# Two-layer block of recurrence, ternary feed-forward, retention and factor mix: the down stage and the norm behind it in another order

## Chip, cores and metric

One Trainium2 chip (trn2), all 8 of its cores. Each core runs the same program on its own data, with no exchange between them. The metric is the device time of the slowest core in microseconds, as the median of several runs.

## The reference

The input `x` is 4 sequences of 256 positions by 256 features, fp32. Four sublayers follow, each with `x = layernorm(x + sublayer(x))`:

```python
# 1  recurrent block with its own feed-forward
xn    = rmsnorm(x, norm1_w)
left  = gelu(xn @ left_W + left_b)
right = rg_lru(causal_depthwise_conv(xn @ right_W + right_b, conv_w, conv_b), ...)   # a scan over positions
x1    = left * right @ out_W + out_b + x
x1n   = rmsnorm(x1, norm2_w)
mlp   = gelu(x1n @ up1_W + up1_b) * (x1n @ up2_W + up2_b) @ down_W + down_b            # 256 -> 768 -> 256
return mlp + x1
# 2  feed-forward with ternary weights (256 -> 1024 -> 256)
scale = mean(|W|) + 1e-8;  wq = clip(round(W / scale), -1, 1) * scale                  # for W_up, W_gate, W_down
return (silu(x @ wu) * (x @ wg)) @ wd
# 3  retention with 16 heads, rotary tables, decay mask, group norm, gate, W_O
# 4  mixed = sum over 8 factors of x @ factors[r], / sqrt(8), + bias
```

So the first norm of the layer is taken of x0 + x1 + mlp, where x0 is the input.

## The kernel before

Each core owns 128 positions of one sequence (OWN) and computes the 128 positions ahead of them (PAST) beside them as far as the recurrence and retention need them; for the first half of a sequence PAST is masked out by a `carry` of 0. Activations lie with positions on the 128 partitions, or turned by TensorE (features on the partitions, 2 chunks of 128) where they are to be multiplied. Every fp32 operand of the large products is split in a high part (rounded to fp32r, `x_hi`, `hidden_hi`, `w_up_hi`, `w_down_hi`) and a low part (`x_lo`, `hidden_lo`, ...), and a product is hi by hi, lo by hi and hi by lo. ACT mostly makes the high parts, DVE the low parts. One line, L333, issues most matmuls (`add`), L339 the transposes (`turn`).

The program is written out by hand for each engine, in one block: the order of the calls in the source is the order in each engine's queue, and an engine stands at its first unfulfilled wait. Semaphores tie the engines together. PSUM banks go round: `FILLS` lists every filling in the order in which TensorE completes it (`filled` counts them), `homes()` gives each a bank in rotation among 7, and a bank opens again once its last reader has counted up `drained`. `CONTINUES` says that `down0` and `down1` go on in the banks of `out0` and `out1` (x1 still lies there), which are held out of the rotation until then. `warm_up(n)` issues n matmuls into a bank that nobody reads.

The stages that the change touches, in the order of time:

- *Recurrent stage.* DVE computes the convolution of both halves (L934, L937), TensorE the gates, ACT sigmoid, tanh, square root and the gelu of `left`. DVE then has for each half `one_tanh` (L947) and its reciprocal (L949), later the scan (L962) and `lru_h` (L967). GpSimd multiplies `i_x` (L1242) and makes `decay` (L1244).
- *x1 and its norm.* The out product, the sum of squares on ACT, a power -0.5 on GpSimd (`power`), `x1n` on DVE, the two transposes `x1T0`, `x1T1` and their rounding `x_hi`/`x_lo`. `scale_sum(n)` adds ACT's sums of absolute values (`absum`, L702) of the n-th ternary weight over the partitions, and `scale_of(n)` on DVE makes the scale of it; `ternary_round` (DVE, L1025) and `ternary_sign` (ACT, L769) each treat one half of a ternary weight.
- *Up stage.* For j = 0, 1, 2 the products `up1_j` and `up2_j` (256 features each), first j = 0 and 1, then j = 2. ACT has `gelu(j)` (L775), DVE the product with up2, `up_product(j)` (L1047), ACT and DVE the parts `hid_hi(j)` (L764) and `hid_lo(j)` (L1018). `down_weights_lo` (L1039) makes the low part of `down_W`.
- *Down stage.* TensorE adds `x0b` = x0 + down_b (by the identity) to both banks, then computes for PAST pieces j = 0, 1, the low weights, and piece 2, then the same for OWN. GpSimd has made `x0b` in the up stage (`plus`, L1170), from the row `down_b` of the tile `wide_rows`.
- *Norm x2.* `moments` (statistics L893, aggregate L895) and `layer_norm` (L905) on DVE, with `power` (L1184, L1190) on GpSimd between them, `x2T0`, `x2T1`, rounding. Then the ternary feed-forward: 64 matmuls of up and gate (`fup_j`, `fgate_j`, j = 0 to 3), SiLU on ACT (L803), the product on DVE (L1087), parts, and the down product of OWN ahead of most of PAST's.

GpSimd also sums the 8 factors by DMAs that accumulate in SBUF, one after another (`add_factor`, L1203). SP issues all weight transfers at the start, and they land in the order of issue.

## Time and profile before

| | |
|---|---|
| median of 3 runs | 86.6 us (86.53 to 88.05) |
| the profiled execution, its own time | 87.06 us |
| its span, slowest core (core 2) | 85.3 us |
| spans of the cores | 83.2 (cores 0, 4), 84.8 to 85.3 (the others) |
| busy share of the span: PE, DVE, ACT, POOL | 85%, 65%, 62%, 32% |
| chain that ended last: PE, DVE, DMA, ACT, POOL | 66%, 13%, 7%, 6%, 2% |

The span runs from the first to the last instruction of the slowest core; the execution's own time has the start and the end of the launch in it too. PE is TensorE, POOL is GpSimd, ACT is ScalarE, DVE is VectorE. Busy shares are means over stages with different limits. The chain is the work that ended last, followed back from its end.

### The profile page before, as it was taken

To read this page: it belongs to the slowest core of one execution; us is meant where nothing else is said; L and a number is where in the kernel's file an instruction comes from. 1 tells how busy PE (TensorE), PEld (TensorE's weight loads), DVE (VectorE), ACT (ScalarE), POOL (GpSimd) and SP (SyncE) were. 2 spreads that over 40 slices of the span, in tenths; PEclk is the share of its full clock that TensorE was granted. 3 is DMA by queue.
4 is the path that set the end of the run, shared out by engine and by line. 5 is a ranking of instruction groups with operands and counts; after the bars stand their busy time and mean duration, and the time that the engine had idled before them with its cause. 6 is when DMAs were issued, how large, how long until landed. Compare 5 with 4: busy or idle time off the path is not lost.

```text
span 85.3 us, 1440 instructions; the slowest of 8 cores (83.2 to 85.3 us)
## 1 busy us (share of the span) xinstructions
PE 72.7 (85%) x498; PEld 61.4 (72%) x498; DVE 55.0 (65%) x126; ACT 52.6 (62%) x106; POOL 26.9 (32%) x54
## 2 busy tenths in 40 slices
PE   4996997999997799998897799999799995899700
PEld 3735986977765699996795599999585784787500
DVE  0050579799877999968963579995848439440170
ACT  4690239899988984877984489961361882332310
POOL 6174220373038218004037604040660581200000
PEclk9999999999999999999999999999999999999985
DMA  1969999999999999942500080806208071000001
GB/s 16 176 192 286 307 347 326 307 362 331 303 316 338 350 315 338 264 73 27 96 8 0 0 122 1 115 8 93 37 0 118 5 95 32 0 8 0 0 0 62
DMA packets 3689, 12.31 MB, mean 144 GB/s; under 512 B 417, under 2 KB 930, under 8 KB 3170
## 3 DMA queue, kind: packets, MB, share of 16 engines
q1 hardware_dynamic: 2450, 10.04, 37.8%
q0 software_dynamic: 1088, 2.10, 15.8%
q10 hardware_dynamic: 144, 0.08, 0.3%
q8 instruction: 4, 0.07, 0.3%
q14 instruction: 3, 0.02, 0.1%
HBM read 12.08 MB, written 0.13 MB: 143 GB/s over the span
## 4 chain that ended last, share of the span: by engine, by line
PE 66%; DVE 13%; DMA 7%; ACT 6%; issue 4%; POOL 2%; SPq 1%; DVEq 0%; POOLq 0%
PE bank L333 56%; DMA w_right<-weights_in 7%; PE unread L350 5%; PE bank L339 3%; DVE w_up_lo L973 2%; DVE probs L1130 2%; DVE conv L937 2%; POOL rs_power L1190 2%; ACT hidden_hi L764 1%; DVE hidden L1047 1%; SPq L300 1%; DVE x_lo L1014 1%; ACT right L709 1%; DVE conv L934 1%; ACT act_out L775 1%
## 5 line engine op out<-in xcount | busy, mean ns | idle before, releaser
L350 PE MATMUL unread<-ones 128*128 128x256 f32 x36 | 12.0, 472 | 1.1 <-POOL ones L1173 1.1
L1203 POOL DMA_DIRECT2D factors<-weights_in x7 | 6.2, 893 | 15.6 <-DMA factors<-weights_in 15.6
L350 PEld LDWEIGHTS unread<-ones 128*128 128x128 f32 x36 | 8.2, 245 | 2.3 <-POOL ones L1173 1.1
L333 PE MATMUL bank<-w_qkvg,x3T 128*128 128x256 f32 (+1 forms) x20 | 5.9, 426 | 0.6 <-ACT x3T L821 0.6
L1018 DVE TENSOR_TENSOR hidden_lo<-hidden,hidden_hi 128x512 fp32r<-128x512 f32 x7 | 4.8, 686 | 1.1 <-ACT hidden_hi L764 0.9
L764 ACT ACTIVATE hidden_hi<-hidden 128x512 fp32r<-128x512 f32 x7 | 4.4, 628 | 1.5 <-DVE hidden L1047 0.7
L333 PE MATMUL bank<-conv,w_gates 128*128 128x128 f32 x32 | 4.0, 279 | 0.7 <-DVE conv L937 0.7
L1190 POOL TENSOR_TENSOR rs_power<-ssq,neg_half 128x1 f32<-128x1 f32 x4 | 2.4, 607 | 6.9 <-ACT squares_out L693 6.9
L333 PEld LDWEIGHTS bank<-w_qkvg,x3T 128*128 128x128 f32 x20 | 3.5, 190 | 1.5 <-issue 1.3
L333 PEld LDWEIGHTS bank<-conv,w_gates 128*128 128x128 f32 x32 | 3.7, 191 | 1.1 <-issue 0.9
L333 PE MATMUL bank<-x_hi,w_up_hi 128*128 128x256 f32 x24 | 3.9, 297 | 0.6 <-ACT x_hi L760 0.4
L973 DVE TENSOR_TENSOR w_up_lo<-w_up_raw,w_up_hi 128x768 fp32r<-128x768 f32 x3 | 4.0, 1348 | 0.0
L333 PEld LDWEIGHTS bank<-x0T,w_right 128*128 128x128 f32 x16 | 2.8, 260 | 1.5 <-DMA w_right<-weights_in 1.4
L333 PEld LDWEIGHTS bank<-x_hi,w_up_hi 128*128 128x128 f32 x24 | 3.1, 188 | 1.1 <-DVE x_lo L1014 0.5
L775 ACT ACTIVATE act_out<-bank,early 128x256 f32<-128x256 f32 x6 | 2.5, 470 | 2.1 <-PE bank L333 2.0
L333 PE MATMUL bank<-x0T,w_right 128*128 128x128 f32 x16 | 3.1, 358 | 0.7 <-DMA w_right<-weights_in 0.7
L949 DVE RECIPROCAL w_rec<-one_tanh 128x256 f32<-128x256 f32 x2 | 3.5, 1753 | 0.1
L1130 DVE TENSOR_TENSOR probs<-bank,tables 128x512 f32<-128x512 f32 x4 | 2.6, 683 | 1.5 <-PE bank L333 1.5
L1087 DVE SCALAR_TENSOR_TENSOR hidden<-bank,qc,act_out 128x512 f32<-128x512 f32 x4 | 3.0, 751 | 0.8 <-ACT act_out L803 0.6
L1184 POOL TENSOR_SCALAR var_eps<-mv 128x1 f32<-128x1 f32 x4 | 0.9, 228 | 8.1 <-DVE mv L895 8.1
L937 DVE SCALAR_TENSOR_TENSOR conv<-right,early,conv 128x128 f32<-128x128 f32 x12 | 3.3, 343 | 0.0
L913 DVE TENSOR_SCALAR x1n<-x,rs_power 128x256 f32<-128x256 f32 x2 | 0.7, 359 | 3.9 <-POOL rs_power L1190 3.9
(205 smaller groups left out, 207.1 us busy)
## 6 DMA issues: line engine op xcount, KB each, us to landing
factors<-weights_in POOLq DMA_DIRECT2D x8, 256.0 KB, 4.3
w_up_raw<-weights_in SPq DMA_DIRECT2D x2, 768.0 KB, 10.2
ffn_up_raw<-weights_in SPq DMA_DIRECT2D x1, 1024.0 KB, 15.7
ffn_gate_raw<-weights_in SPq DMA_DIRECT2D x1, 1024.0 KB, 18.9
w_qkvg<-weights_in SPq DMA_DIRECT2D x1, 1024.0 KB, 22.6
ffn_down_raw<-weights_in SPq DMA_DIRECT2D x1, 1024.0 KB, 25.2
tables<-tables_in SPq DMA_DIRECT2D x1, 838.0 KB, 27.1
w_down_raw<-weights_in SPq DMA_DIRECT2D x1, 768.0 KB, 20.4
```

Of the source, the lines that this page charges most:

```text
L333: return mm(out, stationary, moving, start=start, stop=stop, skip_group_check=True)
L350: mm(unread[:, 0:S], ones[:, 0:P], ones[:, :], start=True, stop=True)
L764: A(hid_h[:, 2 * j:2 * j + 2, :], hid[:, j % 2], ACT.Copy).then_inc(hid_h_ready, 1)
L775: last = A(act_out[:, j % 2, m, :], bank(f"up1_{j}")[:, m * S:(m + 1) * S], ACT.Gelu, bias=v("up1_b", 2 * j + m))
L937: STT(out=dst, in0=tap, scalar=w, in1=dst, op0=ALU.mult, op1=ALU.add)\
L949: V.reciprocal(w_rec[:, h], one_tanh[:, h]).then_inc(rec_ready, 1)
L973: TT(w_up_l[:, k, cols], w_up_raw[:, k, cols], w_up_h[:, k, cols].bitcast(fp32), ALU.subtract).then_inc(up_lo_dve, 1)
L1018: TT(hid_l[:, 2 * j:2 * j + 2, :], hid[:, j % 2], hid_h[:, 2 * j:2 * j + 2, :].bitcast(fp32), ALU.subtract).then_inc(hid_l_ready, 1)
L1087: drains(STT(out=hid[:, j % 2], in0=chunks(bank(f"fgate_{j}")[:, :]), scalar=qc[:, :], in1=act_out[:, j % 2], op0=ALU.mult, op1=ALU.mult), ...
L1130: drains(TT(probs[:, j, :].rearrange("p (g s) -> p g s", s=P), bank(f"scores{j}")[:, :].rearrange("p (g s) -> p g s", s=P), table("causal" ...
L1190: TT(rs_power[:, i:i + 1], base, neg_half[:, :], ALU.pow).then_inc(powers_ready, 1)
L1203: e.dma_start(factors[:, :], w_dram[:, at:at + 2 * D], accum_op=ALU.add).then_inc(loaded["factors"], 16)
```

## The change

On all engines the work between the up stage and the ternary feed-forward is put in another order:

- `down_b` goes to the end of the wide rows in DRAM and is loaded by a DMA of its own, ahead of the up weights, into the tile `x5_sum`, which is otherwise used only at the end. `wide_rows` keeps the other four rows.
- GpSimd adds x0 and `down_b` in the recurrent stage, after both halves of the convolution, and no longer in the up stage, where it had waited for DVE's last `up_lo`.
- TensorE adds `x0b` to each `down` bank behind the transpose `x1T` of that half. `scale_sum(0)` goes behind the first pass of the first up group, `scale_sum(2)` behind the transposes of x2.
- The down product: pieces 0 and 1 of PAST and OWN, the low weights of both, then piece 2 of PAST and of OWN. The bank of `absum2` comes later in the rotation, and the `out` banks are held until `x2T1`.
- ACT: the first `absum` of `ffn_down` ahead of the first gelu, `hid_hi` of j = 1 ahead of `gelu(2)`, the second `absum` behind the last `hid_hi`, the SiLU's table ahead of the first sign, and one sign between the two roundings of x2 instead of one ahead of each and one between.
- DVE: both parts of `down_weights_lo` ahead of the first product, `scale_of(1)` behind the last product, both statistics ahead of both norms, and the second roundings of `ffn_up` and `ffn_gate` with `scale_of(2)` behind the low parts of x2.
- SP: `ffn_down` is loaded ahead of `w_qkvg`.

```diff
--- before.py
+++ after.py
@@ -42,7 +42,8 @@
 EARLY, N_EARLY = spread((("ident", P), ("norm1_w", 2), ("conv_w", 8), ("conv_b", 2), ("a_param", 2), ("right_b", 2),
                          ("left_b", 2), ("ga_b", 2), ("gx_b", 2), ("up1_b", 6), ("up2_b", 6), ("carry", 1)))
 ROWS = {name: n for n, name in enumerate(("out_b",))}
-WIDE_ROWS = {name: n for n, name in enumerate(("norm2_w", "down_b", "gn_w", "gn_b", "f_b"))}
+WIDE_ROWS = {name: n for n, name in enumerate(("norm2_w", "gn_w", "gn_b", "f_b", "down_b"))}
+WIDE_KEPT = 4
 WEIGHTS, N_WEIGHTS = spread((
     ("right", 2 * D), ("left", 2 * D), ("gates", 4 * D), ("out", 2 * D), ("up0", 2 * F), ("up1", 2 * F),
     ("down", 6 * D), ("ffn_up", 2 * E), ("ffn_gate", 2 * E), ("ffn_down", 2 * E), ("qkvg", 8 * D), ("o", 2 * D),
@@ -55,7 +56,7 @@
 
 
 FILLS = ["xT0", "right0", "xT1", "right1", "ga0", "gx0", "ga1", "gx1", "left", "out0", "out1", "x1T0", "x1T1"]
-FILLS += ["absum0", "up1_0", "up2_0", "up1_1", "up2_1", "absum1", "up1_2", "up2_2", "down0", "absum2", "down1", "x2T0", "x2T1"]
+FILLS += ["absum0", "up1_0", "up2_0", "up1_1", "up2_1", "absum1", "up1_2", "up2_2", "down0", "down1", "x2T0", "x2T1", "absum2"]
 FILLS += [f"{name}_{j}" for j in range(EJ) for name in ("fup", "fgate")]
 FILLS += ["fdown1", "fdown0", "x3T1", "q", "k", "x3T0", "vg", "qT", "k_past", "kT", "v_past",
           "scores0", "scores1", "scores2", "scores3", "state", "y0", "y1", "ysum", "yT", "gate_bT", "y_nT", "oT", "usum", "f"]
@@ -63,6 +64,7 @@
 WARM = {"start": 4, "xT0": 1, "xT1": 2, "conv0": 1, "conv1": 0, "scan": 3, "x1": 3, "x2": 3, "x2T": 0, "x3": 1}
 NUMBER = {name: n for n, name in enumerate(FILLS)}
 CONTINUES = {"down0": "out0", "down1": "out1"}
+HELD_TO = "x2T1"
 AHEAD = {"fup_0": ("fdown0", "fdown1")}
 
 
@@ -91,7 +93,7 @@
             take(name, free())
         if name in CONTINUES.values():
             held.add(home[name][0])
-        if name in (list(CONTINUES)[-1], AHEAD["fup_0"][0]):
+        if name in (HELD_TO, AHEAD["fup_0"][0]):
             held.clear()
     return home
 
@@ -134,7 +136,7 @@
         tables = sb("tables", [P, N_TABLES])
         ones = sb("ones", [P, S])
         rows = sb("rows", [1, len(ROWS) * D])
-        wide_rows = sb("wide_rows", [P, len(WIDE_ROWS), D])
+        wide_rows = sb("wide_rows", [P, WIDE_KEPT, D])
         eps_ln, neg_half, neg_magic = sb("eps_ln", [P, 1]), sb("neg_half", [P, 1]), sb("neg_magic", [P, 1])
         scratch = sb("scratch", [P, 4])
         ssq, root, rstd, rs_power = sb("ssq", [P, 2, NH]), sb("root", [P, 2]), sb("rstd", [P, 2]), sb("rs_power", [P, 8])
@@ -229,7 +231,7 @@
         up_hi, up_lo_pool, up_lo_dve = [sem(f"up{k}_hi") for k in range(NC)], sem("up_lo_pool"), sem("up_lo_dve")
         down_hi, down_lo = sem("down_hi"), sem("down_lo")
 
-        x0b_ready = sem("x0b_ready")
+        down_b_loaded, x0b_ready = sem("down_b_loaded"), sem("x0b_ready")
         absums_ready, scale_step, scales_ready = sem("absums_ready"), sem("scale_step"), sem("scales_ready")
         qc_ready, rounded = sem("qc_ready"), [sem(f"{name}_rounded") for name in TERNARY]
         ternary_ready = up_ternary, gate_ternary, down_ternary = [sem(f"{name}_ternary_ready") for name in TERNARY]
@@ -301,16 +303,18 @@
             load(w_right[:, :, :], "right")
             load(w_left[:, :, :], "left")
             load(w_gates[:, :, :, :], "gates")
+            at = WIDE_ROWS["down_b"] * D
+            e.dma_start(x5_sum[:, :], wide_dram[:, at:at + D]).then_inc(down_b_loaded, 16)
             for k in range(NC):
                 load(w_up_raw[:, k, :], f"up{k}")
             load(w_out[:, :, :], "out")
             e.dma_start(rows[:, :], row_dram).then_inc(rows_loaded, 16)
-            e.dma_start(wide_rows[:, :, :], wide_dram).then_inc(wide_loaded, 16)
+            e.dma_start(wide_rows[:, :, :], wide_dram[:, 0:WIDE_KEPT * D]).then_inc(wide_loaded, 16)
             load(raw_ffn["ffn_up"][:, :, :], "ffn_up")
             load(raw_ffn["ffn_gate"][:, :, :], "ffn_gate")
             load(w_down_raw[:, :, :], "down")
+            load(raw_ffn["ffn_down"][:, :, :], "ffn_down")
             load(w_qkvg[:, :, :], "qkvg")
-            load(raw_ffn["ffn_down"][:, :, :], "ffn_down")
             e.dma_start(tables[:, :], table_dram).then_inc(tables_loaded, 16)
             load(w_o[:, :, :], "o")
 
@@ -428,7 +432,8 @@
             for h in range(NH):
                 wait_drained(pe, f"out{h}")
                 turn(f"x1T{h}", x1n[:, h])
-            scale_sum(0)
+                pe.wait_ge(x0b_ready, 1)
+                add(open_bank(f"down{h}")[:, 0:D], ident, x0b[:, h])
 
 
             pe.wait_ge(xh_ready, 2)
@@ -447,6 +452,7 @@
                         keys.append((j, n, open_bank(f"{name}_{j}")))
                         both_passes(keys[-1][-1], up_part(w_up_h, j, n), xh, start=True)
                 if 0 in group:
+                    scale_sum(0)
                     wait_drained(pe, "x1T1")
                 for j, n, out in keys:
                     both_passes(out, up_part(w_up_h, j, n), xl)
@@ -500,15 +506,11 @@
                     for h in order:
                         for j in range(pieces - 1):
                             piece(j, (h,))
+                    for h in order:
                         lo_products(h)
+                    for h in order:
                         piece(pieces - 1, (h,)).then_inc(filled, 1)
-                        if h == first:
-                            scale_sum(2)
-
-
-            pe.wait_ge(x0b_ready, 1)
-            for h in range(NH):
-                add(open_bank(f"down{h}")[:, 0:D], ident, x0b[:, h])
+
             hidden_product("down", (PAST, OWN), FJ, 0, w_down_h, w_down_l)
 
             warm_up(WARM["x2"])
@@ -516,6 +518,7 @@
                 wait_drained(pe, f"down{h}")
                 turn(f"x2T{h}", x2[:, h])
                 add(open_bank(f"fdown{h}")[:, 0:D], ident, x2[:, h], start=True)
+            scale_sum(2)
             warm_up(WARM["x2T"])
 
             pe.wait_ge(xh_ready, 4)
@@ -782,20 +785,20 @@
             absum(3, 1, 1)
             e.wait_ge(loaded["down"], 16)
             A(w_down_h[:, :, :], w_down_raw[:, :, :], ACT.Copy).then_inc(down_hi, 1)
+            absum(4, 2, 0)
             gelu(0)
             gelu(1)
             hid_hi("up2_0", 0)
-            absum(4, 2, 0)
+            hid_hi("up2_1", 1)
             gelu(2)
-            hid_hi("up2_1", 1)
+            hid_hi("up2_2", 2)
             absum(5, 2, 1)
-            hid_hi("up2_2", 2)
+            A(scratch[:, 2:3], eps_ln[:, :], ACT.Silu)
             ternary_sign(0, 0)
-            A(scratch[:, 2:3], eps_ln[:, :], ACT.Silu)
+            x_hi("x2T0", 0)
             ternary_sign(1, 0)
-            x_hi("x2T0", 0)
+            x_hi("x2T1", 1)
             ternary_sign(0, 1)
-            x_hi("x2T1", 1)
             ternary_sign(1, 1)
             e.wait_ge(scales_ready, 1)
             for j in range(EJ):
@@ -1056,23 +1059,23 @@
             ternary_round(0, 0)
             e.wait_ge(down_hi, 1)
             down_weights_lo(0)
+            down_weights_lo(1)
             up_product(0)
-            down_weights_lo(1)
+            up_product(1)
             hid_lo(0, 0)
-            up_product(1)
-            scale_of(1)
             hid_lo(1, 1)
             up_product(2)
-            ternary_round(0, 1)
+            scale_of(1)
             hid_lo(2, 2)
             ternary_round(1, 0)
             moments("down0", "x2_0")
+            moments("down1", "x2_1")
+            drains(layer_norm(x2[:, PAST], "down0", "x2_0"), "down0")
+            drains(layer_norm(x2[:, OWN], "down1", "x2_1"), "down1")
+            x_lo("x2T0", PAST, NH + 1)
+            x_lo("x2T1", OWN, NH + 2)
+            ternary_round(0, 1)
             scale_of(2)
-            drains(layer_norm(x2[:, PAST], "down0", "x2_0"), "down0")
-            moments("down1", "x2_1")
-            x_lo("x2T0", PAST, NH + 1)
-            drains(layer_norm(x2[:, OWN], "down1", "x2_1"), "down1")
-            x_lo("x2T1", OWN, NH + 2)
             ternary_round(1, 1)
             for part in range(PARTS):
                 ternary_round(2, part)
@@ -1235,6 +1238,9 @@
             e.wait_ge(pad_ready, 1)
             TS(right[:, OWN, :, 0:3], right[:, PAST, :, P:P + 3], carry, None, ALU.mult).then_inc(pad_ready, 1)
             add_factor(0)
+            e.wait_ge(conv_ready, NC * NH)
+            e.wait_ge(down_b_loaded, 16)
+            plus(x0b[:, :, :], x0[:, :, :], x5_sum[:, None, :].to_broadcast([P, NH, D])).then_inc(x0b_ready, 1)
 
             for h in range(NH):
                 e.wait_ge(conv_ready, NC * (h + 1))
@@ -1250,11 +1256,6 @@
             e.wait_ge(up_hi[1], 1)
             TT(w_up_l[:, 1, F:2 * F], w_up_raw[:, 1, F:2 * F], w_up_h[:, 1, F:2 * F].bitcast(fp32), ALU.subtract)\
                 .then_inc(up_lo_pool, 1)
-            e.wait_ge(up_lo_dve, 3)
-            e.wait_ge(wide_loaded, 16)
-            plus(x0b[:, :, :], x0[:, :, :], wide_rows[:, WIDE_ROWS["down_b"], :][:, None, :].to_broadcast([P, NH, D]))\
-                .then_inc(x0b_ready, 1)
-
             add_factor(1)
             add_factor(2)
             power("x2_0")
@@ -1333,7 +1334,7 @@
              for has_past in range(2)]
     row = a["L0_attn_out_b"][None, :]
     wide_rows = np.concatenate([wide(a[f"L{n}"]) for n in (
-        "0_attn_norm2_w", "0_attn_down_b", "1_attn_gn_weight", "1_attn_gn_bias", "1_ffn_bias")], axis=1)
+        "0_attn_norm2_w", "1_attn_gn_weight", "1_attn_gn_bias", "1_ffn_bias", "0_attn_down_b")], axis=1)
     ups = np.concatenate([a["L0_attn_up1_W"], a["L0_attn_up2_W"]], axis=1)
     qkvg = np.concatenate([heads(a["L1_attn_W_Q"]), heads(a["L1_attn_W_K"]), heads(a["L1_attn_W_V"]),
                            a["L1_attn_W_G"]], axis=1)
```

## Rows read from the trace of the kernel before

**Rows 1.** Chain of waits on core 2: start us, us, engine, tile, line, count
```profile
29.47 4.96 PE bank L333 x40
...
39.29 0.88 DVE hidden L1047 x2
...
48.29 9.60 PE bank L333 x78
```

**Rows 2.** Timeline of DVE, recurrent stage: start, us, instruction, [idle before, releaser]
```profile
13.28 1.66 DVE L937 SCALAR_TENSOR_TENSOR conv<-right,early,conv 128x128 f32<-128x128 f32 x6
15.51 0.29 DVE L947 TENSOR_SCALAR one_tanh<-tanh_y 128x256 f32<-128x256 f32 x1 [0.57 <-ACT tanh_y L743]
...
22.33 0.43 DVE L967 TENSOR_TENSOR lru_h<-left,conv 128x256 f32<-128x256 f32 x1 [0.28 <-ACT left L709]
```

**Rows 3.** Timeline of POOL (first row) and DVE, up stage
```profile
31.56 1.29 POOL L1170 TENSOR_TENSOR x_and_bias<-x,wide_rows 128x512 f32<-128x512 f32 x1 [3.29 <-DVE w_up_lo L973]
...
31.98 1.42 DVE L1025 TENSOR_SCALAR ffn_up_raw<-ffn_up_raw,q_inv 128x1024 f32<-128x1024 f32 x1
33.32 0.95 DVE L1039 TENSOR_TENSOR w_down_lo<-w_down_raw,w_down_hi 128x768 fp32r<-128x768 f32 x1
...
40.08 0.74 DVE L1025 TENSOR_SCALAR ffn_up_raw<-ffn_up_raw,q_inv 128x1024 f32<-128x1024 f32 x1
```

**Rows 4.** Timeline of ACT, up stage to ternary feed-forward
```profile
33.06 1.78 ACT L775 ACTIVATE act_out<-bank,early 128x256 f32<-128x256 f32 x4 [1.48 <-PE bank L333]
...
37.29 0.84 ACT L775 ACTIVATE act_out<-bank,early 128x256 f32<-128x256 f32 x2 [0.54 <-PE bank L333]
...
38.54 1.05 ACT L702 ACTIVATE abs_out<-ffn_down_raw 128x1024 bf16<-128x1024 f32 x1
...
46.03 0.38 ACT L760 ACTIVATE x_hi<-bank 128x256 fp32r<-128x256 f32 x1 [1.60 <-PE bank L339]
...
47.85 0.38 ACT L760 ACTIVATE x_hi<-bank 128x256 fp32r<-128x256 f32 x1 [0.40 <-PE bank L339]
...
50.45 0.67 ACT L803 ACTIVATE act_out<-bank,qs 128x512 f32<-128x512 f32 x1
51.01 1.14 ACT L769 ACTIVATE ffn_down_ternary<-ffn_down_raw,neg_magic 128x1024 fp32r<-128x1024 f32 x1
```

**Rows 5.** Timeline of DVE, norm x2 and the end of the ternary feed-forward
```profile
42.61 0.18 DVE L895 BATCH_NORM_AGGREGATE mv<-stats 128x2 f32<-128x6 f32 x1
...
43.14 0.14 DVE L1010 TENSOR_TENSOR qc<-qs 128x1 f32<-128x1 f32 x1
43.82 0.54 DVE L905 TENSOR_SCALAR x<-bank,mv,rs_power 128x256 f32<-128x256 f32 x1 [0.54 <-POOL rs_power L1190]
44.52 0.43 DVE L893 BATCH_NORM_STATS2 stats<-bank 128x6 f32<-128x256 f32 x1 [0.15 <-PE bank L333]
...
56.43 0.75 DVE L1087 SCALAR_TENSOR_TENSOR hidden<-bank,qc,act_out 128x512 f32<-128x512 f32 x1
...
59.40 0.43 DVE L893 BATCH_NORM_STATS2 stats<-bank 128x6 f32<-128x256 f32 x1 [0.82 <-PE bank L333]
```

**Rows 6.** Timeline of PE, norm of x1 to the start of the down stage
```profile
27.06 0.44 PE L339 MATMUL bank<-early,x1n 128*128 128x128 f32 x2 [0.38 <-DVE x1n L977]
...
34.41 1.44 PE L333 MATMUL bank<-x_hi,w_up_hi 128*128 128x256 f32 x8
...
37.56 1.02 PE L333 MATMUL bank<-x_and_bias,early 128*128 128x256 f32 x4
```

**Rows 7.** The issue on SP's queue, and the view of DMA issues: us to landing
```profile
7.61 0.74 SPq L297 DMA_DIRECT2D w_qkvg<-weights_in  x1
...
w_qkvg<-weights_in SPq DMA_DIRECT2D x1, 1024.0 KB, 22.6
```

**Rows 8.** Core 6: window with busy times, then granted clock, DMA share, GB/s; its chain
```profile
24.00:30.00 6.00, 4.61 (x26) 3.96 (x25) 5.18 (x7) 5.54 (x13) 2.33 (x2) 0.84 0.99 334
...
28.16 6.48 PE bank L333 x40
```

## The prediction

> **What bounds the kernel now.** I read the chain of waits first, then each engine's timeline over the stages that the change touches. TensorE carries most of the chain: 40 matmuls of the up products without a break, later 78 in a row of the ternary feed-forward, at 9.60 / 78 = 0.12 us each. Between these stretches the chain leaves it: the GELU of the last up bank, its product on DVE (39.29, with 0.88 us for two instructions), the rounding on ACT behind it (40.2), and only then the last third of the down product, first PAST, then 18 matmuls of OWN [rows 1]. The statistics of OWN start at 44.52, and the ternary matmuls only at 48.29 [rows 1, 5]. This stretch, 40 to 48 us, is what the change can shorten. In the recurrent stage ACT is as late as DVE: DVE waits 0.28 us for ACT's `left` [rows 2].
>
> Times below are on the clock of that trace. Its span is 85.3 us and its own time 87.06, so 1.76 lie around the span. The median of the runs is 86.6, 0.46 below this execution; the difference that I work out is taken off the median.
>
> **Recurrent stage: x0 plus bias on GpSimd.** It now waits for all of the convolution, which ends at 13.28 + 1.66 = 14.94. With 0.1 to wake and the 1.29 us of its row it runs from 15.04 to 16.33. DVE's first `one_tanh` starts at 15.51, in the middle of it [rows 2, 3]. What such an overlap costs is in the trace: the same addition stood from 31.56 to 32.85 over a rounding on DVE that began at 31.98. That took 1.42 us, its like elsewhere 0.74; it ended at 33.40, 0.55 after the addition [rows 3], so 0.19 less than its own length after it. By this pattern `one_tanh` (0.29) ends near 16.33 + 0.29 - 0.15 = 16.47 and not at 15.80: 0.67 late. Its reciprocal and the rest up to the scan follow back to back. DVE's wait of 0.28 for ACT covers part, and 0.39 are left on the path. Bounds: 0, if the two don't collide, and 0.54, if `one_tanh` starts only at 16.33 (16.62, 0.82 late). I take **+0.39**. `down_b` itself has long landed by then; GpSimd's next product, `i_x`, slips a little and is needed only after the second reciprocal.
>
> The Trainium skill (SBUF — State Buffer, section Who interferes with whom) says that a DVE tensor_scalar in a 2-port mode and a GpSimd instruction exclude each other, and that the later one waits for the whole of the earlier. The 1.42 us agree to within 0.19. Strictly by that rule the step costs 0.54 and the sum below is 0.15 smaller.
>
> **Up stage.** TensorE: the four matmuls that add x0b, 1.02 us in their row at 37.56, move to the two transposes of x1. Beside these TensorE waits for DVE (0.38 in the row at 27.06) and then for ACT's rounding [rows 6]; they fit there, two by two. Cover gone, they would cost what they do now. The first sum of absolute values, a short matmul, goes behind 16 others, and DVE asks for it only after its low weights. DVE: the rounding at 31.98 has no addition over it and takes 0.66 from start to start (0.74, less 0.08 by which such rows overlap) in place of 1.34. But both halves of `w_down_lo` (0.95, so 0.87 each) now stand ahead of the first product: 31.98 + 0.66 + 0.87 + 0.87 = 34.38, plus 0.88 is 35.26. In the trace it was 33.32 + 0.87 + 0.88 = 35.07 [rows 1, 3]. TensorE waits for that product's bank: 8 matmuls of the last up group took 1.44 us, where 0.96 and a tail of 0.16 would do [rows 6]. So this group ends **0.20 later**, and the last GELU goes from 37.29 to 37.49 [rows 4].
>
> ACT: the first sum over `ffn_down` (1.05 and its read, 1.15) goes into the 1.48 us for which ACT waited ahead of the first GELU, from 31.58 [rows 4]. It needs `ffn_down` in SBUF. That transfer takes the place of w_qkvg, which has the same 1024 KB and landed at 7.61 + 22.6 = 30.2 [rows 7]: 1.4 us of cover, and 0.3 more in the wait.
>
> **Down stage.** The first two roundings are done before the last GELU. It runs 37.49 to 38.33, the product to 39.23, the last rounding from 39.25, 0.94 sooner than in the trace. TensorE starts the down product at 37.56 + 0.20 = 37.76 and never waits: 24 matmuls (pieces 0 and 1 of both halves, the low weights) to 40.64. The rounding ends at 39.88 and the low part at 40.6; they are used at 40.64 and 41.12. The last piece is 6 matmuls a half: PAST ends at 41.36, OWN at 42.08. Statistics follow 0.20 later, as at 44.52 [rows 5]: OWN's at 42.28, **2.24 sooner**.
>
> **Norm.** From aggregate to norm (0.54) were 43.82 - 42.61 = 1.21 us, by way of GpSimd [rows 5]. PAST: statistics 41.56, aggregate 42.03, norm 43.24 to 43.78. OWN: statistics 42.28, aggregate 42.75, GpSimd's queue behind PAST some 0.2, norm 44.15 to 44.69. TensorE turns PAST at 43.83 and OWN at 44.75. Between the two roundings on ACT stands a sign (1.14, 1.04 from start to start): PAST's rounding 44.30, sign 44.59, OWN's rounding 45.63, where 45.22 was possible. Ahead of PAST's rounding ACT waited 1.60 us in the trace, so its queue isn't late there. From OWN's rounding to the first ternary matmul were 48.29 - 47.85 = 0.44 [rows 1, 4], so this one goes at 46.07: **2.22 sooner**.
>
> **Ternary feed-forward.** Here part is given back. DVE: low part of OWN 46.05, second rounding of `ffn_up` to 47.14, the scale of `ffn_down` (0.6, as up to 43.28), second rounding of `ffn_gate` to 48.46 [rows 3, 5]. ACT's two signs wait for these, 47.16 and 48.46, and the first SiLU stands behind both: 49.5. It was at 50.45, 2.16 after the first matmul; now 3.43 after it [rows 4]. From there ACT's queue is as before, so SiLUs, products and roundings come 0.95 sooner. Only the last product, which stood at 56.43 behind TensorE, gains more: it goes at 55.2, and the last low part ends at 57.3. TensorE is through its 64 matmuls at 53.8 and then waits in small pieces for roundings; OWN's down product ends at 57.82, in the trace at 59.40 - 0.20 = 59.20 [rows 5]. So **1.38 of 2.22** survive. Bounds: 0.95, the shift of the first SiLU, and 2.22.
>
> **Sum:** -1.38 + 0.39 = -0.99, 86.6 - 1.0 = **85.6 us**. What follows OWN's statistics keeps its order and moves along. Nobody waits for the other moved DMAs (factors sooner, one more issue on SP, w_qkvg after `ffn_down`).
>
> **Rivals.**
> 1. *ACT's queue is no bound*: the signs find room, the feed-forward stays TensorE's, and all 2.22 count: -1.83, 84.8 us. For it: 78 matmuls without a break now. Against: the first SiLU loses 1.3 us of its lead. Chance 0.17.
> 2. *ACT and DVE bound the feed-forward wholly, and the collision is at its upper end*: -0.95 + 0.54 = -0.41, 86.2 us. Small collisions of the other moved instructions bring it to no change. For it: the long row of small ACT instructions; against: TensorE's last pieces need few of them. Chance 0.18.
> 3. *TensorE's clock falls*, the slower side. On core 6 the stretch from 24 to 30 us had a mean grant of 0.84, so part of it stood at 1.2 and not at 2.4 GHz, after waits of TensorE around x1; its 40 up matmuls took 6.48 us, where core 2's took 4.96: 1.5 [rows 1, 8]. The changed kernel has three waits of 0.3 to 0.5 us between 43.4 and 46.1. If the grant falls behind them, that is +1.5, together +0.5: 87.1 us. Against: the old norm stage has waits too, and the 78 matmuls behind it ran at 0.12 each. It is decided by whether the matmuls from 46.1 on take 0.12 or 0.24. Chance 0.10. The Trainium skill (TensorE: Matmul & The Clock Gate, What's actually happening) says that activity is what releases the throttle; core 6 agrees.
> 4. *`ffn_down` late*: GpSimd's next factor transfer no longer stands behind the addition, so it starts earlier and competes with the weights. If `ffn_down` lands after 31.9, the first GELU and what follows slip by the rest; a landing at 32.9, 2.7 after w_qkvg's, takes the gain away: 86.6. Chance 0.05.
>
> **Chances.** The forecast has 0.50, as 85.2 to 86.0. Two per cent, 1.7 us, is about what a measurement of this kernel can tell from no change. Only rival 1 gets below 84.87, and only a clock that falls twice above 88.3: faster 0.17, same 0.79, slower 0.04. The range reaches from rival 1 with a little more, 84.6, to 86.8, which leaves out the full price of the clock.
>
> **What would show it.** `one_tanh` of the first half longer or later by 0.5 to 0.8 us with the addition over it on GpSimd, and lru_h some 0.4 later; the last up rounding 0.9 sooner, less that shift; the 36 down matmuls in one unbroken row; the statistics of the halves 0.7 apart; the first SiLU over 3 us after the first ternary matmul; short waits of TensorE for `hidden_hi` and `hidden_lo` in the last down product. I am wrong if `one_tanh` is untouched, if the first SiLU doesn't lie behind the signs, or if a lower grant shows.

## The result and the profile after

The changed kernel takes 86.12 us (median of 15 runs, 85.39 to 87.38), the kernel before 87.16 (15 runs, 86.53 to 88.44). The ratio is 0.9876, 95% interval 0.9852 to 0.9901: 1.24% faster, 1.1 us. Forecast were 1.0 us. The 15 runs of before have a median 0.56 above that of the three which the forecast started from, so the ratio is the better comparison. Medians are over all runs, but ratios leave out the executions in which one half of the cores ran over 1% longer at a lower clock, or which took over 1.5% more than the fastest of their kernel (3 of 15 of the changed kernel, and 7 of 12 of `x0b_only` below, whose median over all is 88.23 us). The profiled execution of the changed kernel has its slowest core, core 1, at 84.0 us, the other cores between 82.3 and 83.4.

The convolution ends at 12.65 to 14.67 us over the cores of this one profile. The slowest core, 1, is not late by its weights (`w_right` landed there at 6.96 us, on the others at 6.38 to 7.52): most matmuls of its first product follow each other at 0.21 us and not at 0.11, with a granted clock of 0.50 from 8 to 10 us. Five cores of the kernel before, core 2 among them, show the same 0.21. Such a core is called late below, the others early. All that follows moves with this start, so stages are compared by their length, on the slowest core of each.

| stretch, us | before, core 2 | after, core 1 | change | forecast |
|---|---|---|---|---|
| end of the convolution to first up matmul | 13.04 | 13.10 | +0.06 | +0.39 |
| first up matmul to start of the down part | 9.58 | 9.82 | +0.24 | +0.20 |
| first up matmul to OWN's statistics | 16.54 | 14.33 | -2.21 | -2.24 |
| first up matmul to first ternary matmul | 20.31 | 18.11 | -2.20 | -2.22 |
| first ternary matmul to first SiLU | 2.16 | 3.34 | +1.18 | +1.27 |
| first ternary matmul to OWN's statistics of x3 | 11.11 | 12.29 | +1.18 | +0.84 |
| from there to the last instruction of DVE | 23.65 | 23.66 | 0 | 0 |
| sum | 68.11 | 67.16 | -0.95 | -0.99 |

The sum (68.11 and 67.16) is that of the table's first, fourth, sixth and seventh lines. First the recurrent stage of the changed kernel, DVE, against [rows 2]:

```profile
13.01 1.66 DVE L940 SCALAR_TENSOR_TENSOR conv<-right,early,conv 128x128 f32<-128x128 f32 x6
15.25 0.93 DVE L950 TENSOR_SCALAR one_tanh<-tanh_y 128x256 f32<-128x256 f32 x1 [0.57 <-ACT tanh_y L746]
...
22.01 0.22 DVE L991 TENSOR_SCALAR sp<-conv,early 128x2 f32<-128x2 f32 x1
22.14 0.42 DVE L970 TENSOR_TENSOR lru_h<-left,conv 128x256 f32<-128x256 f32 x1
```

and GpSimd over it:

```profile
14.77 1.26 POOL L1173 TENSOR_TENSOR x_and_bias<-x,x_sum 128x512 f32<-128x512 f32 x1 [4.14 <-DVE conv L940]
```

`one_tanh` takes 0.93 us in place of 0.29 and ends 0.15 after the addition: the collision is there in its foretold size. But `lru_h` starts 7.47 us after the convolution, and it was 7.39. The idle 0.28 of [rows 2] is gone, and `lru_h` even starts 0.09 before the row of `sp` ends.

The up and down stages on DVE, against [rows 3, 5]. The rounding at 31.78 is free of its addition:

```profile
31.78 0.75 DVE L1028 TENSOR_SCALAR ffn_up_raw<-ffn_up_raw,q_inv 128x1024 f32<-128x1024 f32 x1
32.45 1.82 DVE L1042 TENSOR_TENSOR w_down_lo<-w_down_raw,w_down_hi 128x768 fp32r<-128x768 f32 x2
34.18 1.74 DVE L1050 SCALAR_TENSOR_TENSOR hidden<-bank,early,act_out 128x256 f32<-128x256 f32 x4
...
42.10 0.43 DVE L896 BATCH_NORM_STATS2 stats<-bank 128x6 f32<-128x256 f32 x1
...
45.86 0.42 DVE L1017 TENSOR_TENSOR x_lo<-bank,x_hi 128x256 fp32r<-128x256 f32 x1 [0.88 <-ACT x_hi L763]
46.20 0.75 DVE L1028 TENSOR_SCALAR ffn_up_raw<-ffn_up_raw,q_inv 128x1024 f32<-128x1024 f32 x1
...
47.38 0.75 DVE L1028 TENSOR_SCALAR ffn_gate_raw<-ffn_gate_raw,q_inv 128x1024 f32<-128x1024 f32 x1
...
54.39 0.68 DVE L1021 TENSOR_TENSOR hidden_lo<-hidden,hidden_hi 128x512 fp32r<-128x512 f32 x1
55.21 0.75 DVE L1090 SCALAR_TENSOR_TENSOR hidden<-bank,qc,act_out 128x512 f32<-128x512 f32 x1
...
58.17 0.43 DVE L896 BATCH_NORM_STATS2 stats<-bank 128x6 f32<-128x256 f32 x1 [0.82 <-PE bank L337]
```

TensorE, against [rows 6]: the additions of x0b stand beside the transposes, and the down product no longer waits. In the chain of waits it is one piece with the last up group, 54 matmuls in 6.70 us (the second fence is the chain: start, us, tile, line, count).

```profile
26.32 0.60 PE L337 MATMUL bank<-x_and_bias,early 128*128 128x256 f32 x2
26.86 0.44 PE L343 MATMUL bank<-early,x1n 128*128 128x128 f32 x2
27.14 0.60 PE L337 MATMUL bank<-x_and_bias,early 128*128 128x256 f32 x2
27.77 1.20 PE L337 MATMUL bank<-x_hi,w_up_hi 128*128 128x256 f32 x8
...
34.52 1.33 PE L337 MATMUL bank<-x_hi,w_up_hi 128*128 128x256 f32 x8
...
37.59 0.40 PE L337 MATMUL bank<-w_down_hi,hidden_hi 128*128 128x256 f32 x2
...
45.88 0.74 PE L337 MATMUL bank<-x_hi,ffn_up_ternary 128*128 128x256 f32 x4 [0.38 <-ACT x_hi L763]
...
55.22 0.47 PE L337 MATMUL bank<-ffn_down_ternary,hidden_lo 128*128 128x256 f32 x2 [0.45 <-DVE hidden_lo L1021]
...
56.70 0.47 PE L337 MATMUL bank<-ffn_down_ternary,hidden_lo 128*128 128x256 f32 x2 [0.30 <-DVE hidden_lo L1021]
```

```profile
34.66 6.70 PE bank L337 x54
41.38 0.44 DVE stats L896
```

ACT, against [rows 4]: the last rounding at 39.15, 0.83 sooner by its distance from the first up matmul (11.38 and 12.21, from the chain's 40.19). Then the price: the first SiLU is behind two signs, and 1.18 us lie between their starts. ACT also stands idle 1.15 us ahead of the first of them, as DVE's rounding for it comes behind OWN's low part; but the kernel before stood idle as long there, ahead of its one sign (last row here, from its core 2). So it is the second sign that costs.

```profile
39.15 0.63 ACT L767 ACTIVATE hidden_hi<-hidden 128x512 fp32r<-128x512 f32 x1 [1.00 <-DVE hidden L1050]
...
45.45 0.37 ACT L763 ACTIVATE x_hi<-bank 128x256 fp32r<-128x256 f32 x1
46.98 1.15 ACT L772 ACTIVATE ffn_up_ternary<-ffn_up_raw,neg_magic 128x1024 fp32r<-128x1024 f32 x1 [1.15 <-DVE ffn_up_raw L1028]
48.16 1.15 ACT L772 ACTIVATE ffn_gate_ternary<-ffn_gate_raw,neg_magic 128x1024 fp32r<-128x1024 f32 x1
49.22 0.67 ACT L806 ACTIVATE act_out<-bank,qs 128x512 f32<-128x512 f32 x1
```

```profile
49.38 1.16 ACT L769 ACTIVATE ffn_gate_ternary<-ffn_gate_raw,neg_magic 128x1024 fp32r<-128x1024 f32 x1 [1.15 <-DVE ffn_gate_raw L1025]
```

### The profile page after: what moved, and what is told of

The parts are those of the page before. It is cut to its first block, busy times and chain, and to the rows that moved or that the text cites. A ratio compares the mean times of both kernels' runs of the same rounds, so it can differ in the third digit from the quotient of the medians.

```text
span 84.0 us, 1442 instructions; the slowest of 8 cores (82.3 to 84.0 us)
## 1 busy us (share of the span) xinstructions
PE 71.6 (85%) x498; PEld 60.9 (72%) x498; DVE 55.1 (66%) x126; ACT 52.7 (63%) x106; POOL 26.7 (32%) x54
## 4 chain that ended last, share of the span: by engine, by line
PE 54%; DVE 22%; ACT 7%; DMA 6%; issue 5%; POOL 2%; SPq 1%; DVEq 0%
PE bank L337 45%; DMA w_right<-weights_in 6%; PE unread L354 4%; DVE hidden L1090 4%; PE bank L343 3%; DVE w_up_lo L976 2%; DVE hidden_lo L1021 2%; DVE probs L1133 2%; DVE conv L940 2%; POOL rs_power L1193 1%; ACT ffn_gate_ternary L772 1%; DVE stats L896 1%; SPq L302 1%; DVE w_qkvg L1037 1%; DVE x_lo L1017 1%
## 5 line engine op out<-in xcount | busy, mean ns | idle before, releaser
L354 PE MATMUL unread<-ones 128*128 128x256 f32 x36 | 11.5, 456 | 1.1 <-POOL ones L1176 1.1
L337 PE MATMUL bank<-ffn_down_ternary,hidden_lo 128*128 128x256 f32 x16 | 3.2, 291 | 0.7 <-DVE hidden_lo L1021 0.7
```

What stands on the lines that cost most here:

```text
L337: return mm(out, stationary, moving, start=start, stop=stop, skip_group_check=True)
L354: mm(unread[:, 0:S], ones[:, 0:P], ones[:, :], start=True, stop=True)
```

## The experiments

All ratios are to the kernel before, timed on the same chip, with 95% intervals. The lengths are from the profile, on a core without a disturbance of the clock, mostly a late one: up-out is the time from the first up matmul to DVE's last instruction (55.07 before, 54.06 after), up-fup to the first ternary matmul (20.31, 18.11), fup-x3 from there to OWN's statistics of x3 (11.11, 12.29).

| kernel | ratio | up-out | up-fup | fup-x3 |
|---|---|---|---|---|
| changed kernel, 15 runs | 0.9876 (0.9852 to 0.9901) | 54.06 | 18.11 | 12.29 |
| the same again (`after_again`) | 0.9899 (0.9848 to 0.9951) | 54.02 | 18.08 | 12.28 |
| before, only the addition moved (`x0b_only`) | 1.0007 (0.9961 to 1.0053) | 54.96 | 20.18 | 11.12 |
| before, only the down order (`down_order_only`) | 0.9959 (0.9921 to 0.9996) | 54.69 | 19.91 | 11.11 |
| changed, addition back (`x0b_back`) | 1.0071 (1.0047 to 1.0094) | 55.59 | 19.64 | 12.29 |
| changed, old down order (`old_down_order`) | 0.9997 (0.9961 to 1.0033) | 54.79 | 18.85 | 12.28 |
| changed, addition twice (`x0b_twice`) | 0.9908 (0.9882 to 0.9933) | 54.00 | 18.08 | 12.27 |
| changed, sign ahead (`sign_first`) | 0.9862 (0.9833 to 0.9891) | 53.60 | 17.67 | 12.28 |
| changed, rounding early (`round_early`) | 0.9790 (0.9766 to 0.9814) | 53.07 | 18.09 | 11.33 |
| both repairs (`both`) | 0.9740 (0.9710 to 0.9770) | 52.88 | 17.61 | 11.62 |
| the same again (`both_again`) | 0.9768 (0.9732 to 0.9803) | 52.93 | 17.65 | 11.62 |
| both, `w_out` early (`both_out_early`) | 0.9757 (0.9722 to 0.9792) | 52.89 | 17.64 | 11.60 |
| both, rounding first (`both_round_first`) | 0.9804 (0.9770 to 0.9838) | 53.23 | 17.66 | 11.92 |

**The changed kernel again.** 

> The changed kernel itself, beside which the others are read. Both theories: about 1.2% under the kernel before, as in its first comparison (ratio 0.988).

It came out as before within its interval, with the same lengths to 0.04 us. The lengths repeat far better than the times.

**Only the addition.**

```diff
 # kernel before: own DMA for down_b, TensorE adds x0b behind each x1T
+            e.wait_ge(conv_ready, NC * NH)
+            e.wait_ge(down_b_loaded, 16)
+            plus(x0b[:, :, :], x0[:, :, :], x5_sum[:, None, :].to_broadcast([P, NH, D])).then_inc(x0b_ready, 1)
...
-            e.wait_ge(up_lo_dve, 3)
-            e.wait_ge(wide_loaded, 16)
-            plus(x0b[:, :, :], x0[:, :, :], wide_rows[...]).then_inc(x0b_ready, 1)
```

> The kernel before, with only the addition of x0 and down_b moved: its own DMA, GpSimd in the recurrent stage, TensorE's additions at the transposes of x1. Theory A (collision seen, but its cost covered, as the changed kernel's trace suggests): one_tanh takes 0.93 us, lru_h comes under 0.1 us later after the end of the convolution, and the time is that of before within 0.3%. Theory B (my forecast's term): lru_h 0.4 later and the kernel 0.3 to 0.5 us slower. Theory C (the freed rounding on DVE and TensorE's freed 0.9 us count already in the old order): 0.5 us faster.

Theory A holds, 1.0007. `one_tanh` is 0.93, `lru_h` 7.46 after the convolution; my term of 0.39 isn't there. Nor is there a gain: TensorE starts the products of the down stage 9.46 us after the first up matmul, 0.80 sooner than before (10.26, behind the additions), and then waits at its second piece for `hidden_hi`, which still comes behind ACT's old order (TensorE of `x0b_only`, core 2):

```profile
37.54 0.40 PE L336 MATMUL bank<-w_down_hi,hidden_lo 128*128 128x256 f32 x2
38.43 0.51 PE L336 MATMUL bank<-w_down_hi,hidden_hi 128*128 128x256 f32 x2 [0.49 <-ACT hidden_hi L766]
```

On two early cores of this profile the wait grew. ACT stood for the landing of `ffn_down` (core 7, below; 0.68 us on core 1), TensorE then waited 1.26 us for `hidden_hi` on core 7, and from 40 to 44 us the granted clock was 0.61 on both. OWN's statistics came 17.79 and 18.34 us after the first up matmul there, 16.41 on core 2, and core 7 was the slowest of the eight. The lengths in the table are core 2's.

```profile
35.23 1.06 ACT L704 ACTIVATE abs_out<-ffn_down_raw 128x1024 bf16<-128x1024 f32 x1 [1.29 <-DMA ffn_down_raw<-weights_in]
```

**The addition back in the up stage, the rest as changed.**

```diff
-                pe.wait_ge(x0b_ready, 1)
-                add(open_bank(f"down{h}")[:, 0:D], ident, x0b[:, h])
...
+            pe.wait_ge(x0b_ready, 1)
+            for h in range(NH):
+                add(open_bank(f"down{h}")[:, 0:D], ident, x0b[:, h])
             hidden_product("down", (PAST, OWN), FJ, 0, w_down_h, w_down_l)
...
-            plus(x0b[:, :, :], ...)            # GpSimd, recurrent stage
...
+            e.wait_ge(up_lo_dve, 3)
+            plus(x0b[:, :, :], ...)            # GpSimd, up stage
```

> The changed kernel with the addition back in the up stage on GpSimd and TensorE's additions back ahead of the down product; all the rest as changed. Theory A (the move opens room for the new order): the rounding on DVE takes 1.4 us again, the first product and the last up group come 0.6 later, TensorE's down product starts 0.9 more late: statistics of OWN 1 us or more later relative to the first up matmul, 0.8 to 1.3 us slower than the changed kernel. Theory B (the move was worth nothing by itself): within 0.3 us of the changed kernel, or faster by the 0.1 to 0.4 of the recurrent stage.

Theory A holds and its size was short: 1.0071 is 1.7 us above the 0.9876 of the changed kernel and 1.5 above the 0.9899 that it had on this chip, and up-out is 1.5 longer. It is slower than the kernel before. Rows of TensorE, core 2, where up starts at 26.06:

```profile
34.06 0.75 PE L337 MATMUL bank<-x_hi,w_up_hi 128*128 128x256 f32 x4 [0.59 <-DVE hidden L1051]
...
36.55 1.03 PE L337 MATMUL bank<-x_and_bias,early 128*128 128x256 f32 x4
37.22 0.59 PE L337 MATMUL bank<-w_down_hi,hidden_hi 128*128 128x256 f32 x2
```

and of its DVE:

```profile
30.06 1.43 DVE L1029 TENSOR_SCALAR ffn_up_raw<-ffn_up_raw,q_inv 128x1024 f32<-128x1024 f32 x1
31.41 1.81 DVE L1043 TENSOR_TENSOR w_down_lo<-w_down_raw,w_down_hi 128x768 fp32r<-128x768 f32 x2
```

The slowed rounding (1.43) now lies ahead of two low weights and the product for whose bank TensorE waits, so the down stage is reached 0.67 us later (10.49 after the first up matmul, 9.82 in the changed kernel), and the additions with their start take the rest.

**Only the down order.**

```diff
                     for h in order:
                         for j in range(pieces - 1):
                             piece(j, (h,))
+                    for h in order:
                         lo_products(h)
+                    for h in order:
                         piece(pieces - 1, (h,)).then_inc(filled, 1)
                         if h == first:
                             scale_sum(2)
```

> The kernel before with only TensorE's order of the down product changed: pieces 0 and 1 of both halves, low weights of both, last piece of each. Theory A (TensorE's order carries most of the gain): statistics of OWN come 1.0 us sooner relative to the first up matmul, the feed-forward keeps its 11.1 us because ACT's and DVE's queues are the old ones, and the kernel is 0.8 to 1.1 us faster than before. Theory B (the gain needs ACT's and DVE's new order, as the last rounding at 40.2 holds TensorE): less than 0.4 us faster.

Ratio 0.9959, 0.4 us: between the two theories' numbers, at B's edge. TensorE was done with OWN at 42.75, 15.35 after the first up matmul, 1.0 sooner than before, as A said. But DVE's old order lost it again (its DVE, core 2): OWN's norm stands behind PAST's low part, which stands behind ACT, and TensorE waits for it.

```profile
45.19 0.42 DVE L1016 TENSOR_TENSOR x_lo<-bank,x_hi 128x256 fp32r<-128x256 f32 x1 [0.40 <-ACT x_hi L762]
45.80 0.54 DVE L907 TENSOR_SCALAR x<-bank,mv,rs_power 128x256 f32<-128x256 f32 x1 [0.18 <-POOL rs_power L1192]
```

```profile
46.40 0.44 PE L339 MATMUL bank<-early,x 128*128 128x128 f32 x2 [1.23 <-DVE x L907]
```

So the parts of the change don't add up: the addition alone gives 0, the down order alone 0.4, and taking either out of the whole costs 1.5 to 1.7 or 1.1 (the next run). The third part, the order on ACT and DVE, was neither tried alone nor taken out, so what it is worth isn't shown.

**The old down order in the changed kernel.** The diff is the one above, reversed.

> The changed kernel with TensorE's old order in the down product (PAST to its end, then OWN). Theory A (the new order pays because nothing but 12 matmuls is left when the last rounding arrives): OWN's statistics come 1.0 us later relative to the first up matmul, 15.3 in place of 14.3, the first SiLU and the end with them: about 1.0 us slower than the changed kernel. Theory B (ACT's queue of signs bounds the feed-forward and absorbs it): under 0.3 us slower.

OWN's statistics come 15.49 us after the first up matmul, 1.2 later, and the first ternary matmul 0.74 later, since PAST's norm is then done already. The time is 0.9997, 1.1 us above the changed kernel, up-out 0.73. A holds.

**The addition twice.** The first of the two goes into the tile `x2`, which is written again later; the result doesn't depend on it.

```diff
+            plus(x2[:, :, :], x0[:, :, :], x5_sum[:, None, :].to_broadcast([P, NH, D])).then_inc(x0b_ready, 1)
             plus(x0b[:, :, :], x0[:, :, :], x5_sum[:, None, :].to_broadcast([P, NH, D])).then_inc(x0b_ready, 1)
```

> The changed kernel with GpSimd's addition in the recurrent stage done twice in a row (the first into a tile that is written again later). If the two engines exclude each other and only the waits that lay behind one_tanh hid the first addition: one_tanh takes 0.93 + 1.26 = 2.2 us, the cover is used up, the first lru_h comes 8.7 us after the convolution (7.46 in the changed kernel), and the whole is 1.2 us slower than the changed kernel. If GpSimd's additions slow DVE little by little and not whole: one_tanh under 1.5 us and under 0.6 us in all.

Neither: `one_tanh` stays at 0.93, `lru_h` at 7.49 after the convolution, up-out at 54.00, so 2.5 us of additions cost no more than 1.3. GpSimd and DVE on core 1:

```profile
15.13 1.26 POOL L1173 TENSOR_TENSOR x<-x,x_sum 128x512 f32<-128x512 f32 x1 [3.90 <-DVE conv L940]
16.36 1.30 POOL L1173 TENSOR_TENSOR x_and_bias<-x,x_sum 128x512 f32<-128x512 f32 x1
```

```profile
15.62 0.93 DVE L950 TENSOR_SCALAR one_tanh<-tanh_y 128x256 f32<-128x256 f32 x1 [0.58 <-ACT tanh_y L746]
16.58 1.75 DVE L952 RECIPROCAL w_rec<-one_tanh 128x256 f32<-128x256 f32 x1
```

DVE's instruction waits for the one of GpSimd that runs, not for the next in its queue, and the reciprocal, over the second addition, keeps its 1.75.

**The sign ahead of both roundings.**

```diff
+            ternary_sign(1, 0)
             x_hi("x2T0", 0)
-            ternary_sign(1, 0)
             x_hi("x2T1", 1)
```

> The changed kernel with ACT's first sign of ffn_gate ahead of the rounding of x2 PAST, no longer between the two roundings. OWN's rounding waits for TensorE alone; the first ternary matmul comes 0.3 to 0.4 us sooner (17.7 after the first up matmul, 18.1 now), and as DVE's second rounding of ffn_up waits for it too, the first SiLU and the end come sooner by the same: 0.3 to 0.4 us, 0.4% under the changed kernel. Rival: the sign makes PAST's rounding late by 0.3 and with it the start, no change.

By its profile about 0.45 us, in up-fup (17.67) and up-out (53.60), a little over what was expected. By its time 0.1 us, and its interval overlaps that of the changed kernel: not shown by the time.

**The rounding early.** This is the test of the part given back.

```diff
 # DVE
             x_lo("x2T0", PAST, NH + 1)
+            ternary_round(0, 1)
             x_lo("x2T1", OWN, NH + 2)
-            ternary_round(0, 1)
 # ACT: ternary_sign(1, 1) from ahead of the SiLUs to behind the first one
```

> The changed kernel with DVE's second rounding of ffn_up between the two low parts of x2, where DVE waits 0.9 us, and ACT's last sign of ffn_gate behind the first SiLU. Theory A (the part given back lies in ACT's queue, which stood idle 1.15 us ahead of the sign of ffn_up): first SiLU 1.3 us after the first ternary matmul in place of 3.3, OWN's statistics 11.2 to 11.4 after it in place of 12.28, 0.9 to 1.1 us faster than the changed kernel. Theory B (DVE's queue bounds the feed-forward, ACT doesn't): first SiLU sooner but statistics still 12 or more after the first matmul, under 0.3 us faster.

Theory A holds in the lengths, with fup-x3 11.33 in place of 12.28; the ratio of 0.979 is 0.75 us below the changed kernel, a little less than the 0.9 to 1.1 expected. ACT and DVE on core 2, where the first ternary matmul is at 44.31:

```profile
44.25 1.15 ACT L772 ACTIVATE ffn_up_ternary<-ffn_up_raw,neg_magic 128x1024 fp32r<-128x1024 f32 x1
45.63 0.69 ACT L805 ACTIVATE act_out<-bank,qs 128x512 f32<-128x512 f32 x1 [0.23 <-PE bank L337]
```

```profile
43.32 0.90 DVE L1029 TENSOR_SCALAR ffn_up_raw<-ffn_up_raw,q_inv 128x1024 f32<-128x1024 f32 x1
```

The SiLU now waits for TensorE, and ACT's idle 1.15 us are gone. It comes 1.3 us after the first ternary matmul, 2.0 sooner than in the changed kernel, and 0.95 of that reach OWN's statistics. The run changes ACT's order and DVE's at once and doesn't divide the gain between them.

**Both repairs, then with `w_out` ahead of the up weights.**

```diff
+            load(w_out[:, :, :], "out")
+            e.dma_start(rows[:, :], row_dram).then_inc(rows_loaded, 16)
             for k in range(NC):
                 load(w_up_raw[:, k, :], f"up{k}")
-            load(w_out[:, :, :], "out")
-            e.dma_start(rows[:, :], row_dram).then_inc(rows_loaded, 16)
```

> The changed kernel with both repairs: the first sign of ffn_gate ahead of x2's roundings, and the second rounding of ffn_up between the low parts with the last sign of ffn_gate behind the first SiLU. If the two are independent: first ternary matmul 17.7 after the first up matmul (0.4 sooner than in the changed kernel), statistics of OWN 11.3 after it, in all 1.3 to 1.4 us faster than the changed kernel, 0.973 of the kernel before. If DVE's early rounding now makes the low part of OWN late (it has 0.5 us in place of 0.9): 11.6 after it, only 1.0 faster.

> The same with w_out and the row of out_b loaded ahead of the up weights. If the late w_out counts on the slowest core: TensorE's first bias row no longer waits for w_out on any core (17.1 to 17.7 on cores with an early convolution in the changed kernel's runs), and 0.1 to 0.4 us faster than without. If the slowest core is one with a late convolution (14.7 and later), where w_out has long landed: no change of the time, only the early cores' spans are 0.4 shorter.

Both repairs together: 0.974 and, again, 0.9768; 1.2 and 0.95 us below the changed kernel. Its up-out is the shortest of all kernels here (52.88; 52.89 with `w_out` early). The repairs don't add in full (11.62, the second of the two expected numbers): the sign makes PAST's rounding late, so DVE's early rounding comes later, and ACT waits 0.47 us for it (core 3). With `w_out` early the time is the same within the intervals. All its cores start the bias row 3.83 us after their convolution, where early ones waited for `w_out` in the changed kernel. The slowest core of the changed kernel and of `both`, a late one, had not waited either. In `old_down_order` and `sign_first`, though, the slowest core of the profile was an early one that had waited for `w_out` and whose clock then fell.

**The rounding ahead of both low parts.**

```diff
+            ternary_round(0, 1)
             x_lo("x2T0", PAST, NH + 1)
-            ternary_round(0, 1)
             x_lo("x2T1", OWN, NH + 2)
```

> Both repairs, but with DVE's second rounding of ffn_up ahead of both low parts of x2, right behind the norm of OWN. With the sign of ffn_gate ahead of PAST's rounding, DVE's early rounding waited behind PAST's low part and made ACT's next sign late (first SiLU 1.6 after the first ternary matmul, 1.3 with the second repair alone). If that is the cause: SiLU at 1.3, statistics of OWN 11.2 to 11.3 after the first matmul in place of 11.6, 0.3 to 0.4 us faster than both repairs. If instead the low parts then come too late for TensorE's second pass: 11.6 or more, no gain.

> Both repairs once more, on the same chip as the run before it, to compare: 0.974 of the kernel before.

Slower by 0.3 us (up-out 53.23, fup-x3 11.92; by the times 0.3 too, with intervals that overlap), though for a reason that I hadn't among mine. The rounding now starts under a memset of GpSimd (core 3):

```profile
44.12 0.95 POOL L1265 MEMSET qk<- 128x1024 f32 x1
```

```profile
44.20 1.41 DVE L1029 TENSOR_SCALAR ffn_up_raw<-ffn_up_raw,q_inv 128x1024 f32<-128x1024 f32 x1
```

1.41 in place of 0.74: the same collision as the addition's, by an instruction that only writes. The 0.90 of the rounding in `round_early` above is a small one of this kind, 0.35 us of the memset being left when it began (GpSimd of its core 2: 42.72 + 0.95 - 43.32).

## Why the prediction came out

The direction, the likeliest case and the place of gain and loss were right, and 1.0 us stands against 1.1. But two of its terms missed, by -0.33 and +0.34, and hid each other: that the number came so close is luck.

- *Down stage and norm* (-2.24, -2.22): right in its steps. The last group 0.24 later (0.20), 36 matmuls unbroken, statistics of the halves 0.72 apart, sign between the two roundings. One size was off: the last rounding came 0.83 sooner, not 0.94; nothing waited for it. The experiments show that the whole needs both parts that were taken out, which my working assumed and did not say: without the addition's move the new order loses 1.5 to 1.7 us, without the down order 0.7 to 1.1.
- *Recurrent stage* (+0.39): the step that failed is "DVE's wait of 0.28 for ACT covers part, and 0.39 are left". The collision was right (0.93 us, its end 0.15 behind the addition, shown again in every kernel with the addition there). It left 0.06 to 0.08. The shift of 0.65 was 0.45 at the second reciprocal (18.15 - 14.67 = 3.48; it was 17.97 - 14.94 = 3.03 on core 2) and nearly gone at `lru_h`. `lru_h`, which no longer waits, starts 0.09 before the row ahead of it ends, where the waiting one of before started 0.28 behind it: together 0.37 of cover. I counted idle time alone as cover and took the second `one_tanh` as back to back, though it too waited for ACT.
- *Ternary feed-forward* (+0.84 given back): mis-sized, measured 1.18. The first SiLU was right (3.34 after the first matmul, 3.43 forecast). From the SiLU to OWN's statistics it is 8.95 us in both kernels; I had 8.52. The step that failed is "only the last product, which stood at 56.43 behind TensorE, gains more". It did not stand behind TensorE. Its row is 5.99 behind the first SiLU, before it was 5.98 (56.43 - 50.45), and in both kernels it starts 0.13 to 0.14 behind the low part of j = 1, whose buffer it must write: now 54.39 + 0.68 = 55.07 and 55.21, before 55.62 + 0.68 = 56.30 and 56.43 (DVE of before, core 2; TensorE's last matmul of the gate had started at 55.93 and ended by 56.21).

```profile
55.62 0.68 DVE L1018 TENSOR_TENSOR hidden_lo<-hidden,hidden_hi 128x512 fp32r<-128x512 f32 x1
```

  So rival 2's half, that ACT and DVE bound the feed-forward wholly, was the truth in the changed kernel from the first SiLU on. Before, TensorE's 78 matmuls ran beside that chain without a break, and the two bounds lay within 0.1 us of each other. The whole 1.18 is the second sign ahead of that SiLU, and `round_early` gives 0.95 of it back.
- *"Nobody waits for the other moved DMAs"* is wrong for early cores. `w_out` is issued behind one transfer more and landed at 16.9 to 18.2 us, before at 15.2 to 18.1, and on six early cores TensorE waited for it (core 2 of the changed kernel):

```profile
18.21 0.69 PE L337 MATMUL bank<-rows,ones 1*128 1x256 f32 x2 [0.62 <-DMA w_out<-weights_in]
```

  It cost these cores 0.1 to 0.5 us (their first up matmul is 13.24 to 13.57 behind the convolution, on core 1 13.10) and the time nothing, as the slowest core wasn't among them. That the moved DMA is the cause is likely and not shown: in the kernel before one core of eight waited as long (core 6, 0.59), and in the second profile of the changed kernel none waited over 0.15.
- *Rivals*: 1 would have needed the SiLUs to keep their lead; they lost 1.18. 3, the clock: over 40 to 46 and 46 to 58 us the grant was 1.00 on all eight cores in spite of the waits; not so. 4: `ffn_down` landed some 22 us after its issue, at 30.3 to 30.9 us. The slowest core didn't wait for it, but on six early cores ACT did, for 0.23 to 0.76 us. That fitted in the idle time ahead of the first GELU: the down stage starts 9.78 to 9.82 after the first up matmul on all cores. Where this wait was over 1.0 us, on six early cores of `x0b_twice`, `old_down_order`, `both_out_early` and `both_round_first`, the down stage came 0.2 to 0.4 late. So the mechanism is there, and it never reached the slowest core.
- *The collision by rule*: the Trainium skill (SBUF — State Buffer, Who interferes with whom) has the later of the two instructions wait for the whole of the earlier one. The trace agrees to within 0.14 to 0.20 us on the row, and `x0b_twice` agrees that it is one instruction that is waited for. It is the path behind the row that made the cost small.

## What to carry over

Price a delay by following every wait between it and the engine that is next late: each wait for another engine on the way is cover, and it is worth its idle time and the late start with it. When a stage is reordered, list for the next stage what its first instruction is queued behind on each engine; here 2.2 us were won ahead of TensorE's row and 1.2 of them lost since a second sign stood ahead of the first SiLU. When two bounds lie within 0.1 us of each other, as TensorE and DVE did at 56.43, ask the rows which one released the instruction before you count on a gain. Parts of a reorder can be worth nothing alone and 1 to 1.7 us in the whole, so an ablation from both ends says more than one.

## What the runs showed that I hadn't expected

- A DVE tensor_scalar from SBUF to SBUF (`one_tanh`, the roundings) that starts under a GpSimd instruction waits for its end, with reads and writes (two inputs, 1.26 to 1.29 us: 0.93 in place of 0.29, 1.42 in place of 0.74) and with writes alone (memset, 0.95 us: 1.41 in place of 0.74). It ends its own length less 0.14 to 0.20 after GpSimd's, and the trace shows the wait as a long instruction, not as idle time. A tensor_scalar that reads a PSUM bank was not held up: OWN's norm starts under a memset and takes 0.54, as it does with nothing of GpSimd's over it (GpSimd and DVE of the changed kernel, core 1):

```profile
43.83 0.53 POOL L1263 MEMSET k_past<- 128x512 f32 x1
```

```profile
43.92 0.54 DVE L908 TENSOR_SCALAR x<-bank,mv,rs_power 128x256 f32<-128x256 f32 x1 [0.31 <-POOL rs_power L1193]
```

- A waiting DVE instruction gets in between two GpSimd instructions that follow each other without a gap.
- TensorE's granted clock fell to 1.2 GHz for part of the scan stage on single cores, five times in profiles of kernels with `down_b` ahead, each time on a core where TensorE had waited for `w_out`; the first up matmul came there 14.9 to 17.3 us after the convolution in place of 13.1. One is core 5 of `both` (busy times of PE, PEld, DVE, ACT, POOL, then the grant):

```profile
15.00:20.00 5.00, 4.66 (x22) 3.55 (x21) 4.83 (x8) 4.94 (x10) 2.19 (x5) 1.00 1.02 359
20.00:24.00 4.00, 4.00 (x12) 3.22 (x11) 2.85 (x8) 1.80 (x3) 0.00 (x0) 0.57 0.98 326
```

  With `w_out` early no core showed it, but that is one profile, and many cores that waited kept their clock. Core 6 of the kernel before had waited 0.59 for `w_out` and had its low clock later (0.57 from 28 to 32 us), and cores 1 and 7 of `x0b_only` had theirs in the down stage without such a wait. Whether the wait is its cause stays open.
